# Swin block with a separable convolution: the MLP and the convolution one strip later, new orders on all engines

## The diff under test

In step t the MLP now is that of strip t - 2, the map rows too, the taps are of strip t - 4, and the pointwise product of strip t - 5; the pipeline has one step more at its end. The second normalisation of strip t - 1 is made within step t, x1n is turned after the attention is weighed, and multiplied in step t + 1. Each hidden tile has a bank of its own. Each engine has a new order. The two small activations that brought ScalarE's tables in are now table loads. VectorE's taps 6 and 8 are no longer cut in parts.

```diff
+OUT_BANKS = (4, 5)
+HIDDEN_BANKS = (6, 7, 2, 3, 4, 5)
+PROB_BANKS = (0, 1, 6)
+WEIGHED = (3, 4)
+X1_TURNED = ((4, 3, 0), (0, 4, 1))
+PROJECTED = ((0, 4, 5), (4, 3, 6))
 # TensorE: scores
-                    wait(pe, o_ready, nth(t - 1, 1, 0))
-                    wait(pe, h_ready, nth(t - 2, 6, 5))
+                wait(pe, x1t_rest, nth(t - 2, 2, 1))
+                wait(pe, ymap_ready, nth(t - 3, 2, 1))
 # TensorE: turn_x1
+                pe.wait_ge(x1n_ready, nth(t - 1, 1, 0))
                 pe.wait_ge(x1n_rest, nth(t - 1, 1, 0))
...
+                    pe.wait_ge(pt_ready, nth(t, 3, 1))
 # TensorE: hidden, tile i
-                    elif i > 2:
-                        pe.wait_ge(h_ready, nth(t - 1, 6, i - 3))
+                    elif i > 3:
+                        wait(pe, out_ready, nth(t - 6 if t == NS else t - 5, 2, i - 4))
+                        wait(pe, k_copied, nth(t + 1, 1, 0))
+                        wait(pe, q_ready, nth(t + 1, 2, 1))
...
-                    to = bank[(2, 4, 1)[m]][:, 0:n * PT_]
+                    to = bank[HIDDEN_BANKS[i]][:, 0:n * PT_]
 # TensorE: weigh
-                wait(pe, out_ready, nth(t - 4, 2, 1))
+                wait(pe, h_ready, nth(t - 2, 6, 4))
+                pe.wait_ge(k_copied, nth(t + 1, 1, 0))
 # TensorE: step
                 values(t, 0)
                 values(t, 1)
-                turn_x1(t)
                 turn_x(t)
-                pointwise(t, phase, 0)
-                pointwise(t, phase, 1)
...
-                hidden(t, range(0, MC))
+                if t != NS:
+                    pointwise(t, phase, 0)
+                    pointwise(t, phase, 1)
+                hidden(t)
+                if t >= NS - 1:
+                    second_layer(t, 0)
+                if t >= NS:
+                    second_layer(t, 1)
+                    turn_x1(t)
...
                 turn_probs(t, 0)
                 turn_probs(t, 1)
                 turn_probs(t, 2)
-                hidden(t, range(MC, MC + 2))
+                if t < NS - 1:
+                    second_layer(t, 0)
                 weigh(t, phase)
-                hidden(t, range(MC + 2, 2 * MC))
-                begin_second_layer(t, 0)
+                turn_x1(t)
+                second_layer(t, 1)
                 project(t)
-                end_second_layer(t, 0)
...
-                scores(t + 1, 0)
-                begin_second_layer(t, 1)
-                end_second_layer(t, 1)
-                scores(t + 1, 1)
+                scores(t + 1)
 # ScalarE: step (middle steps)
-                    into_map(t, 1)
-                    second_norm(t)
-                queries(t + 1)
-                keys(t + 1)
-                exps(t + 1, 0)
-                exps(t + 1, 1)
-                x1_turned(t + 1, 0)
-                x1_turned(t + 1, 1)
-                exps(t + 1, 2)
...
-                    gelus(t + 1, range(0, 1))
-                    probs_turned(t + 1, 0)
-                    probs_turned(t + 1, 1)
-                    gelus(t + 1, range(1, MC))
-                    probs_turned(t + 1, 2)
-                    gelus(t + 1, range(MC, MC + 1))
-                    gelus(t + 1, range(MC + 1, MC + 2))
-                    attention_out(t + 1)
-                    gelus(t + 1, range(MC + 2, 2 * MC))
-                first_norm(t + 1, (phase + 1) % UNROLL)
-                load_exp(t + 1)
-                into_map(t + 1, 0)
+                queries(t)
+                keys(t)
+                exps(t, 0)
+                exps(t, 1)
+                exps(t, 2)
+                values(t, phase, 0)
+                values(t, phase, 1)
+                x_turned(t, 0)
+                x_turned(t, 1)
+                if t != NS:
+                    outputs(t, phase, 0)
+                    outputs(t, phase, 1)
+                load_gelu(t)
+                gelus(t, range(0, MC))
...
+                probs_turned(t, 0)
+                probs_turned(t, 1)
+                probs_turned(t, 2)
+                second_norm(t)
+                gelus(t, range(MC, 2 * MC))
+                attention_out(t)
+                x1_turned(t, 0)
+                x1_turned(t, 1)
+                into_map(t, 0)
+                into_map(t, 1)
+                first_norm(t, phase)
+                load_exp(t)
 # VectorE: step (middle steps), after the last reciprocal
+                second_part(t, norm_parts)
+                tap(t, phase, 0)
+                second_part(t, norm_between)
+                tap(t, phase, 1)
+                second_part(t, norm_squares)
                 first_sums(t, phase)
...
+                tap(t, phase, 6)
+                tap(t, phase, 7)
...
+                x1_rest(t, 0)
+                x1_rest(t, 1)
                 add_x(t, phase)
-                tap(t, phase, 6, 0, 2)
                 second_sums(t)
-                tap(t, phase, 6, 2, TOP_ROWS)
-                second_part(t, norm_parts)
...
 # GpSimd: step
+                shift(t, 0)
+                shift(t, 1)
+                shift(t, 2)
                 divide(t, 0)
                 divide(t, 1)
                 divide(t, 2)
+                second_scale(t)
+                second_rest(t)
                 first_scale(t)
                 first_rest(t, phase)
-                second_scale(t)
-                second_rest(t)
-                shift(t + 1, 0)
-                shift(t + 1, 1)
-                shift(t + 1, 2)
```

More of the change, by code:

```diff
@@ L115, in steps @@
     def steps(eng, step, first=-4, before=None):
-        for t in range(first, NS + 4):
+        for t in range(first, NS + 5):
             if before and t in before:
@@ L390, in score @@
                                      start=True, stop=True)
[L392 to L396, removed]
-                    wait(pe, o_ready, nth(t - 1, 1, 0))
-                    wait(pe, h_ready, nth(t - 2, 6, 5))
[L399 to L410, removed]
+                pe.wait_ge(q_ready, nth(t, 2, 1))
+                pe.wait_ge(k_copied, nth(t, 1, 0))
+                pe.wait_ge(k0_moved, 32 * (t + 1))
+                wait(pe, x1t_rest, nth(t - 2, 2, 1))
+                wait(pe, ymap_ready, nth(t - 3, 2, 1))
+                if t < 3:
+                    pe.wait_ge(xt_ready, nth(t + 1, 2, 1))
+                for w in range(APART):
+                    score(1, w)
+                for w in range(PAIRS):
+                    score(0, w)
+                    score(2, w)
+                    if w + APART < PAIRS:
+                        mm = score(1, w + APART)
+                    if w + APART == PAIRS - 1:
+                        mm.then_inc(half_scored, 1)
                 for w in range(PAIRS, NWIN):
@@ L441, in values @@
                     return
-                wait(pe, x1_ready, nth(t - 1, 2, i))
-                if t == 0:
+                if i == 0:
+                    wait(pe, x1_ready, nth(t - 1, 2, 1))
+                else:
+                    wait(pe, ymap_ready, nth(t - 3, 2, 0))
+                if 0 <= t < 3:
                     pe.wait_ge(v_ready[i], nth(t, 1, 0))
@@ L474, in hidden @@
[L474 to L483, removed]
+                if has(t):
+                    pe.wait_ge(pt_ready, nth(t, 3, 1))
+                else:
+                    pe.wait_ge(pt_ready, nth(t - 1, 3, 1))
+                for first, n, b in X1_TURNED:
+                    for a in range(n):
+                        mm = pe.transpose(bank[b][0:C, a * PT_:(a + 1) * PT_], x1n[:, first + a, :],
+                                          ident[0:PT_, 0:PT_])
+                    mm.then_inc(x1t_psum, 1)
@@ new lines, in hidden @@
+            def hidden(t):
+                if not has(t - 2):
+                    return
+                for i in range(2 * MC):
+                    half, m = divmod(i, MC)
+                    first, n = HALVES[half]
+                    if i == 0:
+                        pe.wait_ge(x1t_rest, nth(t - 2, 2, 1))
+                        pe.wait_ge(v_ready[0], nth(t + 1, 1, 0))
+                        wait(pe, x1_ready, nth(t - 1, 2, 1))
+                    elif i == 1:
+                        pe.wait_ge(v_ready[1], nth(t + 1, 1, 0))
+                        wait(pe, ymap_ready, nth(t - 3, 2, 1))
@@ L492, in hidden, with second_layer @@
                     pe.matmul(to, w1_low[:, rows], x1T_high[:, tokens], start=False, stop=True).then_inc(h_psum, 1)
[L494 to L505, removed]
-                    return
[L507 to L512, removed]
+            def second_layer(t, half):
+                if not has(t - 2):
+                    return
+                first, n = HALVES[half]
+                pe.wait_ge(h_ready, nth(t - 2, 6, 1 + half))
                 for a in range(n):
-                    pe.matmul(y_tiles[:, first + a], x1[:, (t - 1) % 2, first + a, :],
+                    pe.matmul(y_tiles[half][:, a], x1[:, (t - 2) % 2, first + a, :],
```

(89 more changed lines are left out.)

169 lines of the change are left out of this document (69 added, 100 removed).

## What the kernel has to compute

```python
# block 0, shifted-window attention and MLP
xn   = layer_norm(x, ln1_g, ln1_b)
wins = windows(roll(xn, (-3, -3)))                 # 256 windows of 49 tokens an image
q, k, v = split(wins @ qkv_w + qkv_b); q = q * scale
attn = softmax(q @ k.T + rel_bias[None] + mask)
out  = (attn @ v) @ proj_w + proj_b
x    = x + roll(unwindows(out), (3, 3))
y    = gelu(layer_norm(x, ln2_g, ln2_b) @ fc1_w + fc1_b) @ fc2_w + fc2_b
x    = x + y
# block 1, separable convolution
y = relu(x)
y = depthwise_3x3(y, dw_kernel, padding="SAME") + dw_bias
y = y @ pw_kernel + pw_bias
y = y * inv + (beta - moving_mean * inv)           # inv = gamma / sqrt(moving_var + 1e-3)
```

## Where the time went without the edit

| | before |
|---|---|
| time, median of 3 runs | 768.14 us |
| time of the profiled execution | 766.94 us |
| its span, slowest of 8 cores | 765.1 us (others from 763.2) |
| granted TensorE clock, means of the cores | 0.975 to 0.982 |
| TensorE busy | 678.1 us (89%) |
| VectorE busy | 651.6 us (85%) |
| ScalarE busy | 554.3 us (72%) |
| GpSimd busy | 366.8 us (48%) |

### One profiled run, no edit

How to read it: one execution, slowest core, us unless ns; L and a number is a source line. 1 busy time by engine, 2 the same in 40 slices (tenths; PEclk the granted TensorE clock), 3 DMA queues, 4 the chain that set the end, 5 groups by cost and what they waited for, 6 DMA issues and landing times.

```text
span 765.1 us, 29587 instructions; the slowest of 8 cores (763.2 to 765.1 us)
## 1 busy us (share of the span) xinstructions
PE 678.1 (89%) x10392; PEld 507.6 (66%) x10392; DVE 651.6 (85%) x1685; ACT 554.3 (72%) x1284; POOL 366.8 (48%) x332
## 2 busy tenths in 40 slices
PE   4779999999999989999999999999999999998794
PEld 2466667776766766676676667667766766676563
DVE  6667488898888889888889988888999999988986
ACT  1557878877777887777788777778877777787551
POOL 2744444554653455464445545544564554434410
PEclk9979999999999999999999999999999999999798
DMA  3101001011111101111110111111011111000001
GB/s 94 28 24 29 28 24 38 29 44 43 32 41 39 39 28 45 43 28 45 38 40 28 44 44 31 41 39 40 28 43 44 43 30 39 24 28 28 23 20 53
DMA packets 18346, 28.05 MB, mean 37 GB/s; under 512 B 5196, under 2 KB 11244, under 8 KB 18204
## 3 DMA queue, kind: packets, MB, share of 16 engines
q1 hardware_dynamic: 17916, 25.47, 11.7%
q10 hardware_dynamic: 288, 0.70, 0.3%
HBM read 10.52 MB, written 9.63 MB: 26 GB/s over the span
## 4 chain that ended last, share of the span: by engine, by line
PE 31%; ACT 26%; issue 18%; DVE 15%; POOL 7%; ACTq 1%; DMA 1%; DVEq 0%; SPq 0%; POOLq 0%
PE psum L498 8%; POOL rstd L1327 7%; PE psum L552 5%; DVE stats L1090 4%; PE psum L645 4%; ACT L852 4%; ACT probT L793 4%; ACT hT L784 4%; PE psum L490 3%; ACT x1n L763 2%; ACT qk L725 2%; ACT vw L742 2%; DVE x L1194 2%; DVE acc L1071 2%; PE psum L514 2%
## 5 line engine op out<-in xcount | busy, mean ns | idle before, releaser
L1071 DVE SCALAR_TENSOR_TENSOR acc<-ymap,channel_pack,acc 96x784 f32<-96x784 f32 (+3 forms) x331 | 276.7, 837 | 13.0 <-DVE acc L1071 0.5
L1327 POOL TENSOR_TENSOR rstd<-squares,minus_half 112x7 f32<-112x7 f32 x64 | 133.3, 2082 | 314.5 <-DVE squares L1114 314.5
L498 PE MATMUL psum<-hT,lane_pack 128*96 128x336 f32 (+1 forms) x384 | 141.9, 492 | 0.0
L490 PE MATMUL psum<-x1T_high,w_high 128*128 128x448 f32 (+1 forms) x192 | 77.0, 401 | 35.1 <-ACT hT L784 20.9
L784 ACT ACTIVATE hT<-psum,bfc 128x448 f32<-128x448 f32 (+1 forms) x192 | 104.2, 575 | 3.4 <-PE psum L492 3.2
L1318 POOL TENSOR_TENSOR prob<-prob,srec 128x392 f32<-128x392 f32 x96 | 81.6, 851 | 29.2 <-DVE srec L1044 25.4
L1308 POOL TENSOR_TENSOR prob<-prob,smax 128x392 f32<-128x392 f32 x96 | 84.5, 895 | 14.3 <-DVE smax L1028 11.6
L1194 DVE TENSOR_TENSOR x<-psum,x_in 112x384 f32<-112x384 f32 x64 | 32.4, 507 | 54.9 <-PE psum L645 53.9
L498 PEld LDWEIGHTS psum<-hT,lane_pack 128*96 128x96 f32 x384 | 56.0, 163 | 29.9 <-issue 14.6
L763 ACT ACTIVATE x1n<-x,rstd 112x96 f32<-112x96 f32 x128 | 37.5, 363 | 48.7 <-POOL rstd L1327 48.7
L490 PEld LDWEIGHTS psum<-x1T_high,w_high 128*128 128x128 f32 x192 | 36.4, 190 | 54.6 <-issue 51.1
(11 more groups left out here) (122 smaller groups left out, 1424.7 us busy)
## 6 DMA issues: line engine op xcount, KB each, us to landing
out<-o_tile SPq DMA_DIRECT2D x31, 294.0 KB, 2.8
x_in<-x SPq DMA_DIRECT2D x32, 275.6 KB
k<-qk SPq DMA_DIRECT2D x64, 49.0 KB, 1.9
ymap<-ymap SPq DMA_DIRECT2D x32, 85.5 KB, 2.1
x_in<-x SPq DMA_DIRECT2D x32, 10.5 KB
x_in<-x SPq DMA_DIRECT2D x32, 7.9 KB
channel_pack<-by_channel ACTq DMA_DIRECT2D x1, 440.5 KB, 3.1
lane_pack<-by_lane ACTq DMA_DIRECT2D x1, 245.5 KB, 4.7
```

The source lines that it names most:

```text
L490: pe.matmul(to, w1_high[:, rows], x1T_high[:, tokens], start=True, stop=False)
L498: return pe.matmul(y_tiles[:, first:first + n], w2[:, m, :], hT[:, m, first * PT_:(first + n) * PT_].rearrange("p (j x) -> p j x", j=n), s ...
L1071: last = dve.scalar_tensor_tensor(out=dst, in0=src, scalar=taps[:, i:i + 1], in1=dst, op0=ALU.mult, op1=ALU.add)
L1327: pool.tensor_tensor(b["rstd"][:], b["squares"][:], minus_half[0:PT_], ALU.pow)\
```

## Expected

The old step was read as a loop through GpSimd's power; afterwards TensorE would set the step. From 768 us, 25 us off for steps and net 5 us added (drain 7, start 2 back) gave 748 us, range 734 to 769.

## Measured

Change in run time: -0.43%.

The kernel after takes 764.34 us (median of 9 runs, 763.73 to 766.79) against 768.03 us of the kernel before on the same chip; the ratio is 0.9957, with a 95% interval of 0.9947 to 0.9966. It is faster by 0.43%, 3.7 us. Forecast were 748 us.

The account below looks back on a forecast made before the run.

Parts of the forecast that it names:

- the charge for the drain: At the kernel's end: the MLP before the last also runs without attention beside it, charged 7 us.
- the forecast length: Middle step: 21.3 to 21.7 us expected, with TensorE setting the step.
- One wait of TensorE's: Middle step: TensorE may wait once for the fourth and fifth GELU before weighing; no size given.
- its 1.7 us of idle time: Middle step: TensorE busy 20.6 of 22.3 us, so 1.7 us a step is open to gain.
- the gain of a step: Middle step: about 0.8 us shorter than the 22.3 us read for the old step.
- 25 us for the steps: Whole run: about 0.8 us gained a step over some 31 steps, 25 us.
- 2 us for the start: At the start: one more step has no MLP, so 2 us are given back.
- a loop through GpSimd's 2.17 us power: Middle step: residual sum, statistics, power, then ScalarE waiting to scale x1n, idle 1.5 us a step; the change removes it.
- The banks: MLP products: six banks, so they stop waiting for GELUs; no separate size given.
- The rival: ScalarE's chain: probabilities wait for six hidden products, step say 22.6 us, 782 us; slower by over 0.3% given 0.13.

## Looking back

### Why the prediction was right on the length of the step and wrong on the time

The kernel after was forecast at 748 us (734 to 769), 20 us faster; it took 764.34 us, inside the range but only 3.7 us or 0.43% faster.

**The main cause: the drain gave nearly all of the gain back.** Counted by VectorE's residual sums in the two traces, the first 30 steps became 22.8 us shorter (664.1 to 641.3), and from the 31st residual sum to the end the kernel takes 77.9 us instead of 57.8, 20.1 us more. By the medians of the eight cores it is 23.4 us gained and 19.8 us lost. The step of the prediction that failed is the charge for the drain, put at 7 us. It counted the products of one more MLP that run without attention beside them, not the order in which they stand. Three orders in the last steps cost more than half of it: the hidden products of the last strip stood behind a pointwise product that waited 5.56 us for six whole taps of the convolution on VectorE; VectorE stood idle 3.59 us ahead of the low part of x1T with taps still to make; and in the last attention step the second layer stood ahead of the turning of the probabilities, so the weighing waited 2.98 us for a GELU. With these three put right and the middle steps left as they were, the kernel took 752.92 us, 11.4 us less, and the drain's excess over before fell to 22.8 + 43.7 - 57.8 = 8.7 us. The parts add up: with the pointwise product moved behind the MLP alone the kernel took 760.97 us, and the stretch from the 32nd residual sum to the end fell from 50.8 to 47.7 us in the median of the cores; with three more taps ahead of the low part of x1T it fell to 44.0 us (759.04 us in all); with the probabilities turned ahead of the second layer the last attention step fell from 26.4 to 22.9 us. The 8.7 us that stay are near the 7 us charged.

**The new step had the forecast length, in part by luck.** 21.3 to 21.7 us were forecast, and 21.47 us measured in most steps. One wait of TensorE's was as read: 0.84 us a step before the weighing, for the GELU of the fifth hidden tile. But the forecast kept TensorE's work at 20.6 us a step and let its 1.7 us of idle time shrink, and the traces show the reverse. For the same 325 products of a step it is busy 20.59 us before and 19.94 us after, and idle 1.55 and 1.53 us. Where the busy time went can be seen in the hidden products: within a run of them one of 0.36 us starts every 0.20 us, so they overlap, and each break in the run loses the overlap. In one run of 18 they take 3.47 us (369.89 to 373.36); before, in four runs, they took 4.23 us (2.08 from 387.04, then 0.71, 0.71 and 0.73). The ends of products are modelled in the profile, and no run kept the new order and split the products again, so this account is read from the traces. Less busy time alone does not shorten a step either: with the power made cheap in the kernel before it fell to 20.41 us (median of the steps) and the step stayed at 22.15 us. The step before was put at 22.3 us; it is 22.15 us in most steps, so the gain of a step was 0.68 us instead of 0.8. With the 5.3 us that the first four steps gained, that makes the 22.8 us, where 25 us for the steps and 2 us for the start had been summed.

**What was said to hold the old step was wrong.** The prediction read a loop through GpSimd's 2.17 us power in the second normalisation, since the chain of waits passed over it and ScalarE was idle 1.5 us a step there. With the power made cheap in the kernel before, a middle step stayed at 22.15 us and the kernel took 766.51 us: ScalarE waited for the softmax's shifts instead, which GpSimd starts 7.4 us behind the residual sum in both kernels, when VectorE has the maxima; ScalarE's x1T casts started 9.71 us behind the residual sum for 9.69. With 1.28 us of table load taken out of ScalarE's queue behind those casts (and the rectifier in GELU's place) the step fell to 21.64 us and the kernel to 755.35 us. So ScalarE's unbroken queue from the exponentials over the casts, copies and table load to the GELUs held the step, fed by two limbs of equal length, power and softmax. That both must be shortened to gain is not shown: the run that shortened both met a third constraint (22.73 us a step). That constraint lay near: when VectorE's taps 7 and 8 were put behind the maxima, the low part of x1T came 1.1 us later, and the step grew to 22.73 us. The change helped by taking the x1T casts (0.85 us in the trace) and both limbs' ends out of the stretch ahead of the GELUs, and by letting the hidden products start without x1T of the same step: the weighing starts 16.6 us behind the residual sum (378.04 - 361.40), for 17.6 us before (392.73 - 375.09), and 0.3 us of that is lost behind it. That split is read from the traces; the parts were not run one by one. In the new order the power is off the loop by a run: made cheap there, it left most steps at 21.47 us.

**The banks were right in kind.** The six banks were said to end the wait for GELUs. With the waits of three banks put into the new order, and nothing else, the kernel took 829.69 us, with steps of 23.2 to 23.8 us at full clock and up to 24.8 us where the clock fell. The Trainium skill, Perfetto Trace Analysis, section Optimization Strategy, says that a gap which repeats on the engine that should be busy can mean too few buffers in PSUM; the trace agrees, by TensorE's 1.58 us wait for ScalarE's GELU ahead of a hidden tile in that run.

**The rival** was that ScalarE finds no probabilities to copy until all six hidden products are through, so that its chain grows past the old step (782 us). It did not come: in a middle step ScalarE makes the first three GELUs (329.84 + 1.68 us) until the probabilities are turned, and starts their copies at 331.40 with no idle time. Only in the last attention step did it wait for them, 3.79 us.

### What to carry to other kernels

Make a pipeline deeper only after pricing its last steps as they will stand in each queue: one step of lag costs a drain once, and orders that suit the middle (a product ahead of the MLP, waiting for taps that attention used to hide) can cost half of what thirty steps save, here 11.4 of 22.8 us. Compare TensorE's busy and idle time over whole steps before and after: here the step got shorter while TensorE's idle time stayed at 1.5 us, and only its busy time for the same products fell. A long operation on the chain with idle time before its reader is not yet the cause: shorten it alone and see whether the wait moves to a neighbour of the same length. Where several limbs end together, moving work between engines may make a step longer, so look for the second and third limb's end before moving it.

### What the runs showed of the hardware

- A switch of ScalarE's table cost its load and no more. The load took 1.28 us, began 0.02 us behind the copy ahead of it (387.44 + 0.80), and the next activation started 0.02 us behind its end (388.26 + 1.28, then 389.56). With both loads of a step gone, ScalarE had 61 instructions fewer (1284 to 1223) and 80.1 us less busy time (554.3 to 474.2); 61 loads of 1.283 us are 78.3 us of it. The Trainium skill, ScalarE: Activation LUTs, section What ACT_TABLE_LOAD costs, gives 1283 ns for the load, which the trace confirms, and about 1380 ns of drain on top, which it does not show here; the measurement decides.
- Idle time in the drain cost clock as well. Behind TensorE's 5.56 us of waiting, the pointwise product took 2.90 us, for 1.52 us at full clock (from 744.38), and the hidden products behind it 0.57 us each, for 0.36, until 737.2. From 735.6 to 737.5 us the granted clock was 0.51. From 680 us to the end, which is the drain and some 5 us ahead of it, it was 0.83; before the change, from 703 us, it was 0.86. The Trainium skill, TensorE: Matmul & The Clock Gate, section What's actually happening, says that the throttled state of 1.2 GHz is the default and activity releases it; the trace agrees, with a granted clock of 0.51, the lower of the two levels, behind the wait.
- With the waits of three banks the clock fell in the middle of the kernel too (0.91 from 370 to 390 us), though no single wait of TensorE's in that stretch was longer than 1.6 us. Steps at a granted clock of 1.00 took 23.0 to 23.8 us, eleven at 0.93 took 24.5 to 24.8 us: the lower clock cost some 1.5 us in each. Why it fell in every second or third step and not in all is not shown.
